# Zeros for columns outside the sequence: one shared row in memory, or a row for every partition

## What was changed

A tensor `d_blank` of 128 partitions by 4 by 64 elements is added in memory. It is written once with zeros at the start, and `write_d` waits for one more completion on the semaphore of the zeros. The transfer of zeros into the window reads from `d_blank`, where each of the 512 pieces of 256 bytes has its own address; before, all of them read the same 256 bytes of `d_skew` (strides of 0 for partition and head).

```diff
+        d_blank = nc.dram_tensor("d_blank", (P, GRP, MRP), F32).ap()
...
             for i in range(SRING):
                 zero_background(i)
+            sp.dma_start(d_blank.rearrange("p g c -> p (g c)"), zeros).then_inc(s_z, 16)
             sp.dma_start(xs[:, QT:UNITS, :], xs_rows[:, QT:UNITS, :]).then_inc(s_x[1], 16)
...
                 if g < SRING:
-                    sp.wait_ge(s_z, 16 * SRING)
+                    sp.wait_ge(s_z, 16 * (SRING + 1))
...
                 if window_edge(g) is not None:
                     lo, hi = window_edge(g)
-                    blank = bass.AP(d_skew.tensor, d_skew.offset + WIN, [[0, P], [0, GRP], [1, hi - lo]])
-                    sp.dma_start(win[:, g % BRING, :, lo:hi], blank).then_inc(s_br[g % BRING], 16)
+                    sp.dma_start(win[:, g % BRING, :, lo:hi], d_blank).then_inc(s_br[g % BRING], 16)
```

## The program it belongs to

```python
idx = clip(k - q, -64, 64) + 64
logits = einsum('bhqd,bhkd->bhqk', q, k) + einsum('bhqd,qkd->bhqk', q, embK[idx])
w = softmax(logits)
out = einsum('bhqk,bhkd->bhqd', w, v) + einsum('bhqk,qkd->bhqd', w, embV[idx])
s = out @ Wo.T + bo                       # q, k, v: projections of xn = layernorm(x)
g = silu(fp4_ffn(xn))                     # 128 -> 352 -> 128, blockwise FP4
return x + s * g
```

## Baseline

| | |
|---|---|
| median of 3 runs | 602.94 us (602.75 to 604.77) |
| profiled execution | 601.26 us, span 599.5 us |
| busy PE / DVE / ACT / POOL | 71% / 61% / 47% / 31% of the span |
| chain that ended last | DMA 34%, PE 23%, DVE 14%, issue 11%, SyncE's queue 8%, ACT 8% |
| its largest parts by line | rel_space<-d_skew 22%, p_pv L1279 4%, d_max<-maxT 4%, q_st<-d_max 3% |
| VectorE L969 waiting for rel_space<-d_skew | 29.9 us in 7 waits |
| TensorE L1256 waiting for q_st<-d_max | 49.1 us in 14 waits |
| DMA packets | 111,310, of them 23,359 under 512 B |
| store of zeros to d_skew (x3, 256 KB each) | 2.9 us to landing |

### Profiler output for the unedited kernel

One profiled execution on the slowest core, in us unless ns is written; L12 is line 12 of the kernel. 1 busy time (PEld: TensorE's weight loads), 2 busy tenths in 40 slices (PEclk: granted clock), 3 DMA queues, 4 the chain that ended last, 5 costly groups with the idle time before them and its releaser, 6 DMA issues.

```text
span 599.5 us, 16749 instructions
## 1 busy us (share of the span) xinstructions
PE 425.8 (71%) x6527; PEld 309.7 (52%) x6527; DVE 365.0 (61%) x1063; ACT 279.5 (47%) x645; POOL 186.0 (31%) x271
## 2 busy tenths in 40 slices
PE   3306237896876888886677888886667798967884
PEld 1103114575655565664455665665446566754663
DVE  5984048786554577785464576884465577755621
ACT  3302316664533665554453654654345466643451
POOL 6250002143202342443223151624132053232333
PEclk9999999998887899998988999998799799989998
DMA  7582646475763475576755474476743566533000
GB/s 183 124 176 49 191 150 206 144 219 150 160 171 115 132 203 164 155 211 134 164 124 156 128 229 135 135 220 153 162 140 101 168 176 195 172 106 107 18 12 14
DMA packets 111310, 87.71 MB, mean 146 GB/s; under 512 B 23359, under 2 KB 110977, under 8 KB 111233
## 3 DMA queue, kind: packets, MB, share of 16 engines
q1 hardware_dynamic: 111233, 86.66, 52.7%
HBM read 46.64 MB, written 39.92 MB: 144 GB/s over the span
## 4 chain that ended last, share of the span: by engine, by line
DMA 34%; PE 23%; DVE 14%; issue 11%; SPq 8%; ACT 8%; POOL 2%; DVEq 0%; ACTq 0%; POOLq 0%
DMA rel_space<-d_skew 22%; PE p_pv L1279 4%; DMA d_max<-maxT 4%; DMA q_st<-d_max 3%; PE p_s L1230 3%; DVE f_e L1084 3%; DMA d_skew<-d_rows 3%; ACT pT L736 3%; PE p_t L1259 3%; DVE rel_space L969 3%; PE p_m L1156 2%; PE p_m L1342 2%; SPq L417 2%; PE p_rv L1301 2%; PE p_t L1256 2%
## 5 line engine op out<-in xcount | busy, mean ns | idle before, releaser
L969 DVE CUSTOM_DVE_ANT_1 rel_space<-p_s,rel_space 128x512 f32<-128x512 f32 x246 | 164.7, 677 | 185.6 <-PE p_s L1230 99.7
L736 ACT ACTIVATE pT<-p_t 128x512 f32<-128x512 f32 x256 | 149.4, 601 | 78.4 <-PE p_t L1261 78.0
L1230 PE MATMUL p_s<-k_st,q_st 96*128 96x128 bf16 (+2 forms) x448 | 108.1, 313 | 44.5 <-DVE maxima L969 27.8
L1256 PE MATMUL p_t<-q_st,k_st 99*128 99x128 bf16 x512 | 75.0, 230 | 53.4 <-DMA q_st<-d_max 49.1
L1259 PE MATMUL p_t<-ident,rel_space 128*128 128x128 f32 x512 | 106.2, 291 | 0.0
L1256 PEld LDWEIGHTS p_t<-q_st,k_st 99*128 99x128 bf16 x512 | 46.2, 103 | 82.7 <-DMA q_st<-d_max 51.7
L1230 PEld LDWEIGHTS p_s<-k_st,q_st 96*128 96x128 bf16 x448 | 45.1, 106 | 74.8 <-DVE maxima L969 39.4
L1261 PE MATMUL p_t<-q_st,shift 99*128 99x256 bf16 x256 | 74.6, 291 | 0.0
L1279 PE MATMUL p_pv<-pT,vv 128*9 128x128 f32 x2048 | 68.8, 276 | 0.0
L621 POOL TENSOR_TENSOR f_g<-f_g,f_e 128x352 f32<-128x352 f32 x16 | 15.0, 940 | 169.3 <-DVE f_e L1084 169.3
L756 ACT ACTIVATE d_rows<-p_r 128x512 f32<-128x512 f32 x64 | 38.3, 599 | 61.5 <-PE p_r L1217 46.6
(11 more groups left out here) (163 smaller groups left out, 729.0 us busy)
## 6 DMA issues: line engine op xcount, KB each, us to landing
d_skew<-d_rows SPq DMA_DIRECT2D x64, 512.0 KB, 7.2
rel_space<-d_skew SPq DMA_DIRECT2D x32, 512.0 KB, 4.2
rel_space<-d_skew SPq DMA_DIRECT2D x32, 384.0 KB, 5.9
rel_space<-d_skew SPq DMA_DIRECT2D x32, 128.0 KB, 10.6
d_parts<-qk_parts SPq DMA_DIRECT2D x12, 224.0 KB, 4.2
k_st<-d_parts SPq DMA_DIRECT2D x8, 336.0 KB
k_st<-d_parts SPq DMA_DIRECT2D x8, 224.0 KB
d_parts<-qk_parts SPq DMA_DIRECT2D x12, 128.0 KB, 2.4
```

What stands on the lines that cost most here:

```text
L736: act.activation(pT[:, n % PRING, :, :].rearrange("p a b -> p (a b)"), p_t[n % 2][:, :], ACT.Exp)\
L969: dve.tensor_tensor_reduce(two_blocks(JUNK_AT + n % 2 * WIN), p_s[n % 2][:, :].rearrange("p (a c) -> p a c", c=WIN), two_blocks(ZERO_AT), ...
L1230: last = pe.matmul(p_s[n % 2][:, i * P:end * P], stack(n), k_st[0:SHIFT, b % 2, h // 2, source[i]:source[i] + (end - i) * P], start=True, ...
L1256: pe.matmul(p_t[n % 2][:, i * P:(i + 1) * P], k_st[:, b % 2, h // 2, source[i]:source[i] + P], query_stack(n), start=True, stop=True)
```

## Measured

Faster: a run takes 13.8% less time than it did.

| | before | after |
|---|---|---|
| median | 603.86 us (4 runs, 602.75 to 605.38) | 519.68 us (4 runs, 517.85 to 524.10) |
| ratio after / before | | 0.8615, 95% interval 0.8555 to 0.8676 |
| profiled execution | 601.26 us, span 599.5 us | 524.1 us, span 522.3 us |

A forecast was written before the change was run, and what follows sets the result against it. Bound by transfers where the change acts, not by an engine: the window load holds 22% of the chain that ended last. Of 80 us at most, some 50 were taken as gain, giving 552 us, range 528 to 580.

The forecast's parts named there:

- The main cause: Zeros of edge windows: 512 pieces from the same 256 bytes go one after another, 128 KB at 18 GB/s about 7 us.
- the maxima that wait behind the zeros in the queue: Maxima sent behind the zeros on the same queue wait too; no size of their own given.
- The rival that was named: Zeros' transfer: 256-byte pieces are slow, not the shared row; still 10.6 us, 604 us with the store; no separate chance given.
- The transfer's new time: Zeros of an edge window land with the rest of their window, in 4 to 6 us instead of 10.6.
- The added store: One 128 KB store early in the kernel, beside 256 KB stores of about 3 us each, counted as nothing.
- The pace: VectorE in edge units reaches the middle units' pace: 20 us per pair, 80 us at most.
- the discount: Edge units: next batch's loads and the softmax chain through the maxima stay, so some 50 us, two thirds, of 80.

## Looking back

### Why the forecast had the cause right and the size too small

**The main cause.** In the kernel before, the zeros of an edge window (one of a sequence's first or last unit) were 512 pieces that all read the same 256 bytes of memory. Pieces at one address come through as if one after another, at 15 to 20 GB/s, 13 to 17 ns for each: 10.6 us to landing for 128 KB, with the wait behind earlier transfers. With an address for every piece they land in 4.3 us, and the time goes from 603.86 to 519.68 us. Putting the shared row back, but in the new tensor, gave 615.1 us and 11.1 us to landing; four rows shared by 128 partitions each gave 525.06 us and 4.7 us. So it is the one address, and not the tensor it lies in or the stride of 0. Both causes were in the forecast: the shared row, and the maxima that wait behind the zeros in the queue.

**The rival that was named**, that pieces of 256 bytes are slow as such: wrong. The zeros go in 512 pieces of 256 bytes before and after (23,359 and 23,375 packets under 512 B), and only the addresses differ. The Trainium skill (DMA: Bandwidth & Descriptors, Specifications) puts the least size for full rate at 512 B, which speaks for this rival; here 256-byte pieces landed in 4.3 us beside 384 KB in larger pieces in 3.6 us, so they cost nothing that the time shows.

**The transfer's new time**, forecast at 4 to 6 us: right (4.3 us). **The added store**, counted as nothing: nothing that can be seen; the start of the first unit came 3.3 us earlier, not later.

**The pace**: from 140 to 210 us, where two edge units follow each other, VectorE did 114 instructions in 70 us; at the pace of a unit inside a sequence they would take 50, so 20 us for each of three such pairs and about as much for the single units at both ends: 80 us at most. This was right as a size: the profiled spans differ by 77.2 us, the medians by 84 us, a little over that bound, and a pair of edge units runs at 2.12 instructions per us now, after 1.63, against 2.27 inside a sequence before.

**The step that failed** is the discount on it: "I take some 50, two thirds", because the next sequence's keys and queries are loaded in the same stretches and the softmax chain through the maxima stays. It kept back 30 us of 80, and the edge units, with the waits for their first windows, gave 73.6 us. The maxima kept back nothing. They were no limit of their own but held up by the zeros: they are 6 KB transfers behind them on the same queue, and TensorE's wait for them was 49.1 us before and is 0.3 us after; VectorE's own wait for the windows was 29.9 us and is gone. Both numbers stood in the table of before, and the forecast named the maxima behind the zeros, but then took the chain through them as a reason to expect less. Of the other reason something is left, but less than 30 us: the edge units in which the next sequence is prepared or loaded (3, 4, 7, 8 and 11) now take 27.8 to 30.2 us, and the edge unit 12, which has no further sequence ahead of it, takes 25.4 us as units 13 and 14 do. That is 16.2 us in all; whether the loads are what holds them was not measured.

The two waits come to 79.0 us, close to the 77.2 us by which the spans differ, but that is no proof of the size. They aren't independent (a late window also makes late maxima), so how the loss divides between the wait for the window and the queue behind it stays open. With the shared row put back they came to 89.6 us (54.0 and 35.6) for a span 90.5 us above that of after; with a slow read that no engine waits for they came to 75.5 us for 106.5 us.

That the queue alone suffices is shown by that read of one row, added behind the zeros of each edge window: the kernel took 630.66 us, 111 us more than with no zeros at all, and no window was waited for, but the maxima for 75.5 us. The same bytes moved quickly, from separate addresses and in larger pieces, left it at 524.21 us. The slow read starts behind the zeros and so ends later than the old one did, which may be why it costs more than the old loss; it is not a measure of that loss.

**What is left** for the zeros in the new kernel is nothing that can be seen: with whole windows loaded and the zeros left out, the kernel took 519.93 us.

### What to carry to other kernels

A constant that many partitions read from one place in memory should have several addresses: here four copies in 1 KB were nearly as good as 512. When a transfer is slow, price what stands behind it in its queue as well as what waits for it: add up all the waits for transfers in those stretches, small ones too (49.1 + 29.9 us here), as a first idea of the size, and give a discount only for a limit whose own row shows it. The sign to look for was here a stretch of 1 us with a DMA share of 0.05 to 0.07 and 14 to 20 GB/s; in some of these TensorE and VectorE stood still.

### What the runs showed of the hardware

Reads of one address come through at a rate of their own: in stretches of 1 us in which only they are left, the queue moves 14 to 20 GB/s, 55 to 79 pieces of 256 bytes, at a DMA busy share of only 0.05 to 0.07. That share looks like one engine of sixteen, but it isn't a sign of that. The trace books each such piece at 15 ns (the median), and 79 pieces of 15 ns are 1.19 us, 0.07 of what sixteen engines have in 1 us; what a piece waits is not in it. So busy share doesn't show that the queue is blocked. Here are a stretch of the kernel before, then of the kernel in which the zeros came from the first row of the new tensor alone (615.1 us), and then of the new kernel while it loads edge windows. The columns are start and end, length, busy share (and instructions) of PE, PEld, DVE, ACT and POOL, granted clock, DMA share, GB/s:

```profile
530.00:531.00 1.00, 1.00 (x24) 0.76 (x17) 1.00 (x4) 0.07 (x1) 1.00 (x2) 1.00 0.07 20
```

```profile
544.00:545.00 1.00, 0.00 (x0) 0.00 (x0) 0.00 (x0) 0.85 (x2) 0.84 (x3) 1.00 0.05 14
545.00:546.00 1.00, 0.00 (x0) 0.00 (x0) 0.00 (x0) 0.00 (x0) 0.92 (x3) 0.72 0.16 46
...
548.00:549.00 1.00, 1.00 (x7) 0.74 (x6) 0.53 (x1) 0.81 (x2) 0.00 (x0) 0.50 1.05 344
...
552.00:553.00 1.00, 1.00 (x40) 0.87 (x39) 0.32 (x3) 0.27 (x1) 0.40 (x1) 0.87 0.07 20
```

```profile
250.00:251.00 1.00, 1.00 (x24) 0.79 (x26) 0.85 (x4) 0.92 (x3) 0.11 (x1) 1.00 1.07 210
251.00:252.00 1.00, 1.00 (x67) 1.00 (x59) 0.96 (x5) 0.23 (x1) 0.00 (x0) 1.00 1.14 176
```

With one row, the share is 0.05 at 14 GB/s at 544 us and back at 0.07 and 20 GB/s at 552 us, with a burst of 344 GB/s of other transfers between; in the new kernel the share is above 1.0 while zeros and windows move together.

A second price may have come with the standstill: after TensorE had stood still, its granted clock fell to 0.50, 1.2 GHz (from 0.72 at 545 us to 0.50 at 548 us in the second of these groups). The same 6,527 matmuls were busy for 425.8 us before and 403.0 us after, and the mean granted clock went from 0.938 to 0.957. So 22.8 us of TensorE's busy time came back without any change to its work; how much of that is the clock, and how much lay on the path, was not measured.
